# Two moves outside the edge loop of a graph network: a load of edge attributes placed later, and an index split placed behind the update's products

## What was changed

The attributes of the first three groups are loaded where all were loaded before; the rest is issued by SyncE after the first columns' store, behind a wait for the four writes of the first table and ahead of the loads in `late`. ScalarE waits for the first part at the start and for the rest from group 1 on. The dst split moves from ahead of the update's products to behind them.

```diff
--- before.py
+++ after.py
@@ -30,6 +30,7 @@
 KINDS = ("src", "dst")
 
 FIRST_ACT_TILE = (2, 1)
+EA0_FIRST = 3 * G * F_EDGE0
 
 
 FETCH_FROM = (6, 6)
@@ -175,7 +176,7 @@
         mask_words = q1[:].bitcast(i32)
         mask_ps = q1[:].bitcast(bf16)[:, 0:2 * LO * G].rearrange("p (b c) -> p b c", b=2)
 
-        names = """ea0_in loads_late bdt_in iota_in idx_src_in idx_dst_in zeroed prep prod_done red_done
+        names = """ea0_in ea0_first_in loads_late bdt_in iota_in idx_src_in idx_dst_in zeroed prep prod_done red_done
             silu_done s_ready oh_dve oh_act dist_done w_done  scat_done   y_mm x_in
             y_copied y_written ys_in y_high y_sub1 y_mid y_sub2 y_out table_written
             w_copied pass_done agg_ready aggn_mm aggn_ready tp_mm tp_prod tp_red
@@ -224,7 +225,7 @@
             sp.dma_start(tab_n[:], x_n).then_inc(S["x_n_in"], 16)
             sp.dma_start(w_y_raw, w_y_d.rearrange("(a f) c -> f a c", f=F)).then_inc(S["w_y_in"], 16)
 
-            sp.dma_start(ea0_all[:], ea0).then_inc(S["ea0_in"], 16)
+            sp.dma_start(ea0_all[:, 0:EA0_FIRST], ea0[:, 0:EA0_FIRST]).then_inc(S["ea0_first_in"], 16)
             hi_line = hi_rows.rearrange("r t k e -> (r t k e)").unsqueeze(0)
             lo_line = lo_rows.rearrange("r k t e -> (r k t e)").unsqueeze(0)
             sp.wait_ge(S["hi_ready"], 1)
@@ -252,6 +253,8 @@
                 load_lo(0, b, 1)
             store_columns(0)
             sp.dma_start(ys[:], ea1[:, 0:CH1]).then_inc(S["ys_in"], 16)
+            sp.wait_ge(S["y_written"], 64)
+            sp.dma_start(ea0_all[:, EA0_FIRST:], ea0[:, EA0_FIRST:]).then_inc(S["ea0_in"], 16)
             for dst, src in late:
                 sp.dma_start(dst, src).then_inc(S["loads_late"], 16)
 
@@ -582,8 +585,7 @@
             split_weights(0, LAYERS * FF, 0)
 
             dve.wait_ge(S["pass_done"], 1)
-            split_hi("dst")
-            dve.sem_inc(S["hi_dst_ready"], 1)
+
 
 
             dve.wait_ge(S["aggn_ready"], 1)
@@ -604,6 +606,9 @@
                     out=u_n[:, k * HALF * F:(k + 1) * HALF * F],
                     in_=part.rearrange("p (x i) -> p x i", i=F), axis=AX.X,
                     op=ALU.add).then_inc(S["tp_red"], 1)
+            split_hi("dst")
+            dve.sem_inc(S["hi_dst_ready"], 1)
+
             def rows(of):
                 return of[:].rearrange("p (m f) -> p m f", f=F)
 
@@ -723,6 +728,8 @@
 
             def first_group(g, u, b, behind=True, ahead=True):
                 if ahead:
+                    if behind:
+                        act.wait_ge(S["ea0_in"], 16)
                     copy_ea0(g + 1, 1 - b)
                 if behind:
                     copy_mid(g - 1, 1 - b)
@@ -740,7 +747,7 @@
                 silu(g, b)
                 copy_high(g, b, act_msg, S["silu_done"], g + 3)
 
-            act.wait_ge(S["ea0_in"], 16)
+            act.wait_ge(S["ea0_first_in"], 16)
             copy_ea0(0, 0)
             first_group(0, 0, 0, behind=False)
             with act.Fori(0, ROUNDS - 1) as i:
```

## The program it belongs to

```python
x_j = node_features[col]
m = silu(einsum('ei,ej,ijh->eh', x_j, edge_attr_8, W_msg_tp) * norm_msg_tp)
agg = segment_sum(m @ W_msg_lin * norm_lin, row, n_nodes)
u = silu(einsum('ni,nh,ihk->nk', node_features, agg, W_upd_tp) * norm_upd_tp)
x = layernorm(x + node_features + u @ W_upd_lin * norm_lin)
# three layers, mean over the edges of each dst node
w = relu(edge_attr_16 @ Wn + bn).reshape(E, 16, 16)
h = segment_sum(einsum('ei,eio->eo', h[src], w), dst, n) / cnt + h @ Wr + b
```

## Where the time went without the edit

| what | before |
|---|---|
| median of 3 runs | 3241.32 us (3241.16 to 3243.75) |
| the profiled execution's own time | 3245.51 us |
| its span in the profile | 3243.3 us |
| mean granted TensorE clock | 0.974 of full |
| VectorE busy | 3025.1 us (93%) |
| TensorE matmul busy | 2840.2 us (88%) |
| ScalarE busy | 2641.1 us (81%) |
| `ea0` load: issued, size, issue to landing | 4.56 us, 3136 KB, 14.3 us |
| SyncE's queue (q1) from 5 to 24.5 us | 4.14 MB, 56.5% of 16 engines |
| all queues from 27 to 46 us | 2.24 MB, mean 118 GB/s |

### Its profile

The page is one execution under the profiler, slowest core; times in us unless marked ns, Lnnn a source line. Parts: engine busy times, 40 slices in busy tenths (PEclk is TensorE's granted clock), DMA queues, the critical chain, the costliest instruction groups (busy, mean ns, idle before and its releaser), DMA issues.

```text
span 3243.3 us, 72750 instructions
## 1 busy us (share of the span) xinstructions
PE 2840.2 (88%) x18946; PEld 2270.9 (70%) x18946; DVE 3025.1 (93%) x5570; ACT 2641.1 (81%) x4446; POOL 2242.7 (69%) x2359
## 2 busy tenths in 40 slices
PE   4888787777799999999988888888888888888887
PEld 3666666666477777777767777777776777777776
DVE  5999999999799999999979999999998999999998
ACT  4888888887488888888868888888887888888886
POOL 4777777775466666666647777777775777777774
PEclk7999999999799999999989999999998999999999
DMA  8544444444122222222222222222222322222221
GB/s 175 132 130 137 134 133 135 133 131 133 35 63 63 63 63 63 63 63 63 61 48 66 64 69 64 68 65 64 69 58 59 69 64 67 66 64 69 64 69 38
DMA packets 262871, 262.26 MB, mean 81 GB/s; under 512 B 60688, under 2 KB 185000, under 8 KB 262580
## 3 DMA queue, kind: packets, MB, share of 16 engines
q1 hardware_dynamic: 186788, 205.93, 21.4%
q0 software_dynamic: 75488, 54.16, 11.4%
q10 hardware_dynamic: 560, 1.81, 0.1%
HBM read 219.50 MB, written 42.15 MB: 81 GB/s over the span
## 4 chain that ended last, share of the span: by engine, by line
DVE 34%; PE 26%; issue 10%; DVEq 3%; ACT 1%; DMA 0%; POOL 0%; ACTq 0%
DVE msg L469 13%; PE acc L905 13%; DVE prod L434 10%; DVE spread L504 5%; PE q L899 4%; PE cnt L860 4%; PE w_ps L847 3%; DVE onehot L488 2%; PE cnt L869 1%; DVE rest L475 1%; ACT parts L718 1%; DVE x_masked L523 1%; DVE q L494 1%; DVEq L431 1%; DVEq L428 0%
## 5 line engine op out<-in xcount | busy, mean ns | idle before, releaser
L305 POOL DMA_INDIRECT xg<-node_table,idx_src x1764 | 1665.7, 944 | 755.2 <-issue 455.3
L905 PE MATMUL acc<-onehot,spread 128*128 128x392 bf16 x9408 | 1648.0, 332 | 92.3 <-DVE spread L504 91.9
L905 PEld LDWEIGHTS acc<-onehot,spread 128*128 128x128 bf16 x9408 | 1338.2, 146 | 340.5 <-DVE spread L504 104.1
L695 ACT ACTIVATE dist<-iota,neg_hi 128x392 bf16<-128x392 f16 x2646 | 1394.0, 607 | 0.0
L702 ACT ACTIVATE onehot<-dist 128x2744 bf16<-128x2744 bf16 (+1 forms) x392 | 944.3, 2409 | 35.2 <-PE acc L905 2.3
L469 DVE TENSOR_REDUCE msg<-prod 128x128 f32<-128x2048 f32 (+1 forms) x392 | 786.4, 2006 | 0.0
L504 DVE TENSOR_TENSOR spread<-q,parts 128x1024 bf16<-128x1024 bf16 x1176 | 736.8, 681 | 0.0
L434 DVE SCALAR_TENSOR_TENSOR prod<-w_ps,xg 128x512 f32<-128x512 f32 x1176 | 726.8, 678 | 4.9 <-DMA xg<-node_table,idx_src 4.7
L305 POOL DMA_INDIRECT yg<-y_table,idx_dst x588 | 574.9, 978 | 212.4 <-issue 176.2
L847 PE MATMUL w_ps<-w_now,ea 112*128 112x256 bf16 x2352 | 348.1, 278 | 163.3 <-DVE prod L434 163.3
L860 PE MATMUL cnt<-cols_now,tab_parts 98*128 98x256 bf16 x3528 | 445.0, 277 | 4.5 <-ACT xg L787 4.5
(11 more groups left out here) (119 smaller groups left out, 1163.1 us busy)
## 6 DMA issues: line engine op xcount, KB each, us to landing
cols_now<-one_hot_columns SPq DMA_DIRECT2D x294, 196.0 KB
ea<-edge_parts SPq DMA_DIRECT2D x294, 192.0 KB
xg<-node_table,idx_src POOLq DMA_INDIRECT x1764
lo_all<-lo_rows SPq DMA_DIRECT2D x394, 64.0 KB
one_hot_columns<-cols_new SPq DMA_DIRECT2D x50, 392.0 KB
hi_all<-hi_rows SPq DMA_DIRECT2D x50, 196.0 KB
yg<-y_table,idx_dst POOLq DMA_INDIRECT x588
edge_parts<-yh SPq DMA_DIRECT2D x147, 64.0 KB
```

Source lines behind the costliest of these rows:

```text
L305: pool.indirect_dma_start(out=to[:, b, t * width:(t + 1) * width], out_offset=None, in_=rows, in_offset=bass.IndirectOffsetOnAxis(ap=idx[w ...
L695: ins = nc.scalar.activation(dist[:, t - first, :], iota[:], ACT.Abs, bias=neg_hi[:, bass.ds(local * G + t, 1)])
L905: last = nc.tensor.matmul(acc[:, 0:HI], columns_of[:, :, t], onehot[:, b, t, :], start=False, stop=end and n == 2 and t == G - 1)
```

## On the chip

The edit hardly moved the run time (+0.24%).

The changed kernel takes 3250.06 us (median of 8 runs, 3245.54 to 3252.32) beside 3241.31 us (8 runs): ratio 1.0024, 95% interval 1.0013 to 1.0035, so 4.2 to 11.3 us slower. The span of the profiled execution went from 3243.3 to 3249.2 us, VectorE's busy time from 3025.1 to 3025.3 us: the same work, with more standing still.

What follows compares the result with a forecast made beforehand. The change was taken to act only outside the repeated edge groups, on waits at the start and in the node update, each paid once. Update -2.0 and start -2 gave about -4 us: 3237.5 us, range 3233.8 to 3242.0 us.

Steps and rivals of the forecast that it cites:

- The split off the path, -2.0 us: Node update: about 2.0 us of dst split ahead of the first product would fit VectorE's 4.14 us hole; worth -2.0 us.
- The start about 5 us earlier: Start: without most of the 3,136 KB load, gathers and first one-hot columns each begin about 5 us earlier.
- 8 us of engine time for 3.0 MB: Start, ahead of the late loads: the deferred 3.0 MB take about 8 us of engine time.
- So much of that busy time is waiting that can overlap: Start, 27 to 46 us: only 2.24 MB moved, so deferred transfer can overlap waiting; at best all 5 us stay.
- the 97%: Start, 27 to 46 us: the two queues' packets took 65.2% and 31.9% of the engines' time, together 97%.
- The bad case: Start: load and gathers serialise, second columns 6 us later, less 2 us: +4 us, 3245.3 us; slower overall given 0.05.

## Review

### Why the prediction was wrong

The prediction was 3237.5 us, about 4 us faster, with 3233.8 to 3242.0 us as its range; measured were 3250.06 us against 3241.31 us, a ratio of 1.0024 (1.0013 to 1.0035). Main cause: the 3.0 MB were moved into the one stretch at the start in which the 16 DMA engines were already 89% busy with gathers and small loads, and ahead of the hi rows, the index rows from which VectorE makes the second set of one-hot columns, so that those rows landed later. These second columns, which open the first products, started at 53.1 to 53.9 us in three kernels (the changed one, one with the load alone deferred, one with the load on another queue) and at 45.6 us in two without the deferral: 7.9 us later on average. With the load, and the 13 small loads behind it, issued behind the hi rows they started at 33.34 us.

- **The split off the path, -2.0 us: right in the kernel before, not sure beside the load.** It was said that 2.0 us of split stand ahead of the first product and fit into a hole of 4.14 us behind the products. With the split moved alone, the way from the last clearing matmul to the first product went from 8.00 to 5.98 us and the hole to 2.60 us; the whole kernel measured 0.9992 (0.9982 to 1.0001). What the split is worth hangs on when TensorE is done. With the load alone deferred that way is 6.45 us and not 8.00 us, as the pass's last 48 matmuls took 9.73 us at a granted clock of 0.83 (before: 8.15 us at 1.00) and VectorE was through with its other work earlier. In the changed kernel's profiled execution they took 10.93 us, and VectorE stood idle for 2.74 us ahead of the first product, so by this row 2.0 us of split there would have cost nothing.
- **The start about 5 us earlier: the mechanism right, the size off.** The first table's writes and the first hi rows do get through sooner without the large load, but the gathers that wait for the table began at 20.7 to 22.3 us in five kernels with the whole load deferred, against 24.5 and 25.0 us: 3.2 us on average. The last write was issued at 16.54 us and its gathers started at 21.98 us, so 5.4 us of that remained beside only 0.33 MB of other transfers in SyncE's queue (8.6 us beside 0.99 MB before).
- **8 us of engine time for 3.0 MB: right.** With the load on a queue of its own its packets took 7.9 us of the 16 engines.
- **"So much of that busy time is waiting that can overlap": this step failed.** From the low 2.24 MB in 19 us it was read that the 97% were partly empty, and the start was put at -2 us, midway between +1 us (a full stretch with some idle time filled) and -5 us (the load free). In the order of the change no time was gained by overlap. From the first gather to the second columns the stretch grew from 21.1 to 31.9 us, by 10.8 us and so by more than the load's 8 us; the engines were busy for 25.1 us of it instead of 18.8 us, 6.3 us more, and idle for 6.8 us instead of 2.3 us. Less the 2.5 us of earlier start that is 8.2 us in place of -2 us. Room for overlap was there only behind the transfer on which VectorE waits: with the large and the late loads behind the hi rows, the way from the first gather to the third columns was 3.9 us longer than before, with the change 10.7 us longer.
- **The bad case was too mild.** It had the second columns 6 us later, +4 us in all. Its own figures, 5 us of earlier start and 8 us of transfer with nothing idle filled, give 3 us later, so the 6 us have no working; and the range ended at 3242.0 us, below this case's 3245.3 us. Measured were 2.5 and 10.8 us. With the split's 2.0 us off, 8.2 us leave about +6 us, without that gain +8 us; both lie inside the measured 4.2 to 11.3 us.

A rival fell as well: that the hi rows suffer from standing behind the load in SyncE's queue. Issued by ScalarE on another queue the load left the second columns at 53.49 us and the kernel at 1.0020 (1.0010 to 1.0029). The Trainium skill, page "DMA: Bandwidth & Descriptors", section "Issuing engines are not separate DMA queues", says that DMAs of all issuing engines run interleaved on the same 16 engines, so that another issuer saves only its sequencer's time; the trace agrees, with 53.49 us beside 53.87 us. What the order of issue can do is let the hi rows go first: with both the large and the late loads behind them the second columns started at 33.34 us and the kernel was level with the one before (1.0002, 0.9992 to 1.0012), though the products of the second group then waited 10.4 us for gathered rows. That its time was no better than level has another side too: all its executions ran at a lower mean granted clock (0.966 to 0.972 beside 0.972 to 0.978), for a reason that was not tried.

What stays open: why the stretch grew by more than the load's own 7.9 us. About 4.5 us of it are idle engine time, and with only half the load deferred the stretch already grew by 8.0 us. In the changed kernel the hi rows took 4.85 us from issue to the columns, while the gathers were done (3.0% of the engines' time); how much of the rest is uneven load among the engines was not tried. Nor is it shown how much of a busy share is work. A gather's packet took 0.65 us on average in that stretch of the kernel before and 0.47 us in the changed one, so its price is not fixed, and part of the time may well be waiting, as the prediction had it; the step that failed is that this made room for the load. From the second columns to the end of the first pass the profiled executions took 755.5 to 762.4 us in six kernels with the same work there, at granted clocks of 0.94 to 0.98 from 150 to 300 us, so differences of a few us between single profiled spans say little.

### What to carry to other kernels

Before a load is deferred, look at the stretch that it goes into, not only at the one that it leaves, and at what is issued behind it there. Here the DMA engines were 89% busy in that stretch though only 2.3 MB moved in it, and a load worth 7.9 us of their time made it 10.8 us longer, as an engine waited for a small load that stood behind. If a load must go to such a place, issue the small load on which the next step waits ahead of it: in two kernels that differ in this alone the second columns started at 33.34 us instead of 49.55 us, which made the kernel level with the one before, not faster. Another issuing queue did not help here (53.49 us beside 53.87 us).

### What the runs showed of the hardware

Issues of SyncE took longer wherever the large load was in flight. Its three `wraw` issues, 1.38 us in the kernel before, took 7.61 us in the changed one and 11.32 us with the large load on ScalarE's queue, where SyncE's own queue held less. So a slow issue need not come from that queue's own bytes, and it puts off every later issue of that engine: the hi rows went out 13 to 15 us later. It does not follow the engines' busy share either, which was 89% in the kernel before and 79 to 84% in these. What such an issue waits for is not shown.

The time of a gather's packet is no fixed price: 0.65 us on average in the kernel before (314 packets, 60.3% of 21.1 us), 0.47 us in the changed one (384 packets, 35.5% of 31.9 us).
